# In the light turns DVE searches the next index first and decodes, finds the term and folds behind the share scans

## The chip, the cores and the metric

The kernel runs on one core of a Trainium2 chip. The metric is the device time of one execution in microseconds, lower is better; a time of a kernel is the median of several executions.

## What is computed

The inputs are x (6250 x 256), a list of 106250 edges (src, dst, sorted by dst) with one angle each, and the weights of a small attention block. Two residual blocks follow each other:

```python
def rotation_matrix(rots, idx_i, idx_j, ndim):      # edges whose ends lie under 256 act, one after the other
    def step(mat, t):
        i, j, theta = t
        ri, rj = mat[i], mat[j]
        mat = mat.at[i].set(cos(theta) * ri - sin(theta) * rj)
        mat = mat.at[j].set(sin(theta) * ri + cos(theta) * rj)
        return mat, None
    return scan(step, eye(ndim), (idx_i, idx_j, rots))[0].T

x = x + layernorm(x) @ rotation_matrix(edge_weight, src, dst, 256)
x = x + ffn(layernorm(x))     # slices by softmax, attention over 64 slices in 8 heads, projection back
```

The rotations are a strict sequence: each changes two rows of the matrix that the next one reads.

## The kernel before, in words

Five phases follow one another, each closed by a barrier of all engines: edges (find which edges act, make tables in DRAM), rotations (build the 256 x 256 matrix), tokens, slices and output. The change lies in the second half of the rotations phase.

That phase walks over the acting edges in groups of 4 x 127 ranks. The number of groups comes from the data. The first groups are applied in full, in a loop over n. What remains are "light" terms, in which one side of a rotation falls on the last row, and each of those groups is worked off by `light_turn(q, k, ahead)`, one function on each engine. `j = q * 2 + k` is the number of the turn, k picks one of two buffers. `light_groups` writes out the turns: one with ahead 4, a loop of pairs with ahead 4, and then turns with ahead 3, 2, 1 and 0. `ahead` says how many later groups still need preparing, so the last turns do less. With this data the loop runs once and there are seven turns, with ahead 4, 4, 4, 3, 2, 1 and 0.

What a group needs before its turn comes by three stages, each of which runs some turns ahead:

- Index: DVE compares the ranks with the starts of the rows (`compare_rows`, four of them, each for 128 ranks), adds the rank, limits the sum to the table and casts it to an integer (`index_i` for even turns, `later_index_i` for odd ones).
- Term: POOL gathers an offset d per rank with four indirect DMAs (`gather_d` into `gathered_d`, `gather_later` into `later_d`). DVE adds it to the index (`term_f`) and limits it (`term_i`, in `find_term_end`, which signals `term_ready`).
- Record: POOL gathers the record with four indirect DMAs (`gather_terms` into `raw`). Before that it waits for `term_ready` and for `decoded`, since `raw` is a single buffer that DVE must have read. DVE decodes it (`decode_begin`, `decode_target`, `decode_active`, `decode_end`) into `fresh` and folds it (`fold_begin`, `fold_end`) into `light[k]`.

In POOL's light turn `gather_terms` stands ahead of `gather_d` or `gather_later`. The d gathered in one turn is the one that DVE adds in the next.

The work of a turn itself goes to and fro between the engines. DVE makes `hot` for the next turn (`mark_targets`, from `fresh`), then runs two keep scans (`keep_rows`). PE makes the decay products of the next turn from `hot` and from diagonals that ACT makes of `light`, and reads the kept rows into `before_ps`. DVE multiplies these (`scaled`), ACT makes diagonals of that, PE makes the share products (`y_ps`, then `t_ps`; four matmuls each), and DVE runs the two share scans over them (`share_rows`). In turns 0, 3, 4 and 5 PE also applies a block of the last full group.

Each engine works its instructions in the order written. Within DVE the class `Chain` keeps an instruction from reading what an earlier one has not yet written: `mark` counts an instruction, `settle` waits for all that are counted, `link` does both.

Of the kernel before, what the change touches and what calls it, by code (L numbers as in the profile page):

```python
# [25 lines left out]
ALU = mybir.AluOpType  # L26
# [3 lines left out]
P = 128  # L30
# [517 lines left out]
def rotations_phase(nc, v):  # L548
# [13 lines left out]
    D, GB, K2, ROWS, LEVELS = v["D"], v["GB"], v["K2"], v["ROWS"], v["LEVELS"]  # L562
    TABLE, MAX_GROUPS, GROUP_RANKS = v["TABLE"], v["MAX_GROUPS"], v["GROUP_RANKS"]
# [3 lines left out]
    first_mask, second_mask, rank = v["first_mask"], v["second_mask"], v["rank"]  # L567
# [13 lines left out]
    with ExitStack() as ctx:  # L581
        def sb(name, shape, dt=F32):
            return ctx.enter_context(nc.sbuf_tensor(name, shape, dt))
# [7 lines left out]
        index_f = sb("index_f", [P, GB])  # L591
        index_i = sb("index_i", [P, GB], I32)
# [36 lines left out]
        share_diag = v["carve"](10 * ROOM + GB * P, P, GB, P)  # L629
        kept = v["carve"](11 * ROOM, P, K2, GB * P + 1)  # L630
        turned_m = v["carve"](0, P, K2, D)
        later_index_f = sb("later_index_f", [P, GB])
        later_index_i = sb("later_index_i", [P, GB], I32)
        later_d = sb("later_d", [P, GB], I32)
# [204 lines left out]
        def _(dve):  # L839
# [3 lines left out]
            def compare_rows(b):  # L843

                return dve.scalar_tensor_tensor(look[:, b, :], row_start[:, 1:ROWS], rank[:, b:b + 1],
                                                row_gap[:, 1:ROWS], ALU.is_le, ALU.mult,
                                                accum_out=look_sum[:, b:b + 1])
# [35 lines left out]
            def decode_target():  # L883

                dve.scalar_tensor_tensor(fresh[:, TARGET, :], second[:, :], float(-D), raw[:, :, 0],
                                         ALU.mult, ALU.add)
                return dve.tensor_scalar(active[:, :], second[:, :], second_mask[:, 0:1], first_mask[:, 0:1],
                                         ALU.mult, ALU.add)

            def decode_active():  # L890
                return dve.tensor_tensor(active[:, :], active[:, :], present[:, :], ALU.mult)

            def decode_end(group):
                dve.tensor_tensor(fresh[:, AT_TARGET:AT_OTHER + 1, :].rearrange("p c b -> p b c"),
                                  raw[:, :, 2:4], active[:, :].unsqueeze(2).to_broadcast([P, GB, 2]),
                                  ALU.mult).then_inc(decoded, 1)
# [51 lines left out]
            def fold_begin():  # L948

                return dve.scalar_tensor_tensor(spill[:, :], fresh[:, TARGET, :], float(LAST), fresh[:, AT_OTHER, :],  # L950
                                                ALU.is_equal, ALU.mult)

            def fold_end(k):
                dve.tensor_tensor(light[k][:, 0, :], fresh[:, AT_TARGET, :], spill[:, :], ALU.add)
                dve.tensor_tensor(light[k][:, 1, :], fresh[:, AT_OTHER, :], spill[:, :],
                                  ALU.subtract).then_inc(light_ready, 1)
# [14 lines left out]
            def share_rows(j, k, h):  # L971

                dve.wait_ge(share_done, j * K2 + (K2 - h))
                dve.tensor_tensor_scan(share[k][:, h, :], decay[k][:, h, :], share_ps[h],
                                       share[1 - k][:, h, GB * P - 1:GB * P], ALU.mult, ALU.add).then_inc(shared, 1)

            def light_turn(q, k, ahead):


                j = q * 2 + k  # L980
                if ahead > 0:
                    mark_targets(1 - k)
                if not (isinstance(j, int) and j == 0):

                    dve.wait_ge(carried, j)
                keep_rows(j, k, 1).then_inc(kept_ready, 1)
                keep_rows(j, k, 0)
                if ahead > 3:
                    if not isinstance(q, int):
                        c.settle()  # L990
                    compare_rows(0)
                dve.wait_ge(before_done, j + 1)
                dve.tensor_tensor(scaled[:, :], light[k][:, 1, :], before_ps, ALU.mult).then_inc(scaled_ready, 1)
                if ahead > 1:
                    c.mark(decode_begin(j + n + 2))
                    if ahead > 3:
                        compare_rows(1)
                    c.settle()
                    c.mark(decode_target())
                    if ahead > 3:  # L1000
                        compare_rows(2)
                    c.settle()
                    c.mark(decode_active())
                    if ahead > 3:
                        c.mark(compare_rows(3))
                    c.settle()
                    decode_end(j + n + 2)
                if ahead > 2:

                    if k == 0:  # L1010
                        dve.wait_ge(later_gathered, q * (16 * GB) + 16 * GB)
                        c.mark(dve.tensor_tensor(term_f[:, :], later_index_f[:, :], later_d[:, :], ALU.add))
                    else:
                        dve.wait_ge(d_gathered, (q + n) * (16 * GB) + 3 * (16 * GB))
                        c.mark(dve.tensor_tensor(term_f[:, :], index_f[:, :], gathered_d[:, :], ALU.add))
                if ahead > 3:
                    to_f = index_f if k == 0 else later_index_f
                    c.mark(dve.tensor_tensor(to_f[:, :], look_sum[:, :], rank[:, :], ALU.add))
                if ahead > 1:
                    dve.wait_ge(decoded, j + n + 3)  # L1020
                    c.mark(fold_begin())
                    c.settle()
                if ahead > 2:
                    find_term_end()
                if ahead > 3:
                    c.mark(dve.tensor_scalar(to_f[:, :], to_f[:, :], float(TABLE - 1), None, ALU.min))
                if ahead > 1:
                    fold_end(k)
                if ahead > 3:
                    c.settle()  # L1030
                    if k == 0:
                        dve.tensor_copy(index_i[:, :], index_f[:, :]).then_inc(index_ready, 1)
                    else:
                        dve.tensor_copy(later_index_i[:, :], later_index_f[:, :]).then_inc(later_ready, 1)
                if ahead > 1:
                    c.mark(dve.tensor_scalar(rank[:, :], rank[:, :], float(GROUP_RANKS), None, ALU.add))
                if not (isinstance(j, int) and j == 0):
                    dve.wait_ge(shared, j * K2)
                share_rows(j, k, 1)
                share_rows(j, k, 0)  # L1040

            n = groups(dve)
            m = light_pairs(dve)
# [982 lines left out]
```

## Time and profile before

| what | us |
|---|---|
| median of three runs | 629.97 (628.65 to 632.25) |
| the profiled execution | 633.9 |
| its span, first to last instruction | 632.1 |
| light turns, within the span | about 175 to 257 |
| DVE busy in the whole span | 428.1 |
| PE busy in the whole span | 494.1 |

The time of an execution is the span and a little around it. The light turns are about an eighth of the span. In rows of the trace, buffers that share one block of memory go by its name: `wt_sb` stands for hot, decay, share, kept and their like.

### The profile page before, as it was taken

What the parts mean: (1) busy time and instruction counts of PE and PEld (TensorE: products, weight loads), DVE (VectorE), ACT (ScalarE), POOL (GpSimd) and SP (SyncE); (2) the same over time, 40 slices, a digit from 0 to 9 for tenths busy, and PEclk for the clock granted to TensorE, in tenths of its full rate; (3) what the DMA queues carried; (4) which work ended last, traced back from release to release, by engine and by line L of the source; (5) the groups of instructions that cost most, each with busy time, mean ns of one, the idle gap of its engine ahead of it and who ended that gap; (6) DMA issues with size and microseconds to landing.
All of it is one profiled execution on the core that took longest, in us unless ns stands there. A gap on an engine that the chain in (4) does not pass through costs nothing. (4 is left out here: it accounts for less than half of the span.)

```text
span 632.1 us, 9192 instructions
## 1 busy us (share of the span) xinstructions
PE 494.1 (78%) x2079; PEld 343.1 (54%) x2079; DVE 428.1 (68%) x1123; ACT 257.1 (41%) x835; POOL 256.2 (41%) x277
## 2 busy tenths in 40 slices
PE   0823601188776777679999999999999997899997
PEld 0412400166665776445565655656556555788886
DVE  6999994677867656567878787787887756122222
ACT  0301600156552333144555545555455554333332
POOL 2000004588566630025555454554545550892000
PEclk9975955589976678688999999999999999899999
DMA  9953310000000000000000000000000000122222
GB/s 265 259 94 107 109 37 17 1 3 0 1 2 1 2 1 1 1 0 1 1 0 0 0 0 0 0 0 0 0 0 0 2 1 2 37 75 74 73 74 71
DMA packets 12281, 20.76 MB, mean 33 GB/s; under 512 B 3980, under 2 KB 10870, under 8 KB 12010
## 3 DMA queue, kind: packets, MB, share of 16 engines
q1 hardware_dynamic: 9428, 20.42, 11.8%
q0 software_dynamic: 2304, 0.10, 0.5%
q8 instruction: 8, 0.13, 0.1%
q14 instruction: 13, 0.11, 0.1%
q10 hardware_dynamic: 528, 0.00, 0.0%
HBM read 9.87 MB, written 10.65 MB: 32 GB/s over the span
## 5 line engine op out<-in xcount | busy, mean ns | idle before, releaser
L1742 PE MATMUL logit_ps<-wxs,normed_t 128*125 128x512 f32 x200 | 91.8, 602 | 3.1 <-ACT normed_t L1701 3.1
L1758 PE MATMUL zt_ps<-weights,normed 125*128 125x512 f32 x200 | 90.0, 593 | 0.0
L1975 PE MATMUL sum_ps<-q_sb,here 128*125 128x256 f32 x400 | 88.3, 384 | 1.7 <-ACT here L1955 1.7
L1975 PEld LDWEIGHTS sum_ps<-q_sb,here 128*125 128x125 f32 x400 | 76.2, 191 | 13.8 <-ACT here L1955 2.1
L1553 POOL TENSOR_TENSOR deviation<-deviation,minus_half 125x4 f32 (+1 forms) x26 | 26.3, 1010 | 114.2 <-DVE deviation L1612 114.2
L1557 POOL TENSOR_TENSOR logits<-logits,top 125x512 f32<-125x512 f32 x50 | 52.2, 1044 | 43.4 <-DVE top L1629 43.4
L1989 DVE TENSOR_TENSOR done<-sum_ps,x_sb 125x256 f32<-125x256 f32 x50 | 21.2, 424 | 70.2 <-DMA out_x<-done 53.2
L1742 PEld LDWEIGHTS logit_ps<-wxs,normed_t 128*125 128x125 f32 x200 | 37.9, 190 | 52.1 <-issue 51.2
L1758 PEld LDWEIGHTS zt_ps<-weights,normed 125*128 125x128 f32 x200 | 36.0, 190 | 35.9 <-issue 35.9
L1684 ACT ACTIVATE logits<-logits 125x512 f32<-125x512 f32 x50 | 31.5, 630 | 57.7 <-POOL logits L1557 57.7
L1720 PE MATMUL rotated_ps<-mat_t,x_t 128*125 128x256 f32 x200 | 51.0, 401 | 3.5 <-DVE deviation L1612 3.5
L1677 ACT ACTIVATE normed<-x_sb,shift,deviation 125x256 f32 (+1 forms) x50 | 27.3, 593 | 64.9 <-DVE shift L1619 64.1
L1955 ACT ACTIVATE here<-wt_sb 128x500 f32 x50 | 30.9, 621 | 55.8 <-PE sum_ps L1975 55.3
L1565 POOL TENSOR_TENSOR weights<-logits,total 125x512 f32<-125x512 f32 x50 | 51.2, 1044 | 2.3 <-PE zt_ps L1758 2.3
L1689 ACT ACTIVATE wt_sb<-wt_ps 128x125 f32 (+1 forms) x200 | 51.5, 297 | 0.0
L1720 PEld LDWEIGHTS rotated_ps<-mat_t,x_t 128*125 128x125 f32 x200 | 39.5, 199 | 21.2 <-issue 15.0
L1628 DVE TENSOR_TENSOR logits<-logit_ps,bias_bc 125x512 f32<-125x512 f32 x50 | 34.6, 691 | 21.6 <-PE logit_ps L1742 21.4
L1689 ACT ACTIVATION_READ_ACCUMULATOR wt_sb<-wt_ps (+1 forms) x200 | 46.1, 232 | 0.0
L773 POOL DMA_INDIRECT raw<-term_table,term_i x32 | 32.9, 1029 | 27.2 <-DVE term_i L873 19.3
L1384 PE MATMUL rt_ps<-wt_sb 128*128 128x128 f32 x112 | 23.9, 382 | 21.0 <-DVE wt_sb L960 15.1
L1962 POOL TENSOR_TENSOR x_sb<-x_sb,bout_bc 125x256 f32 x50 | 34.3, 737 | 13.0 <-POOLq L1792 13.0
L788 POOL MEMSET wt_sb<- 128x1024 f32 x1 | 1.0, 952 | 93.7 <-SPq L581 93.7
(293 smaller groups left out, 936.9 us busy)
## 6 DMA issues: line engine op xcount, KB each, us to landing
out_x<-done SPq DMA_DIRECT2D x50, 125.0 KB
x_sb<-in_x SPq DMA_DIRECT2D x1, 5600.0 KB
term_table<-wt_sb SPq DMA_DIRECT2D x1, 2975.0 KB
d_table<-wt_sb SPq DMA_DIRECT2D x1, 743.8 KB
x_sb<-in_x SPq DMA_DIRECT2D x1, 650.0 KB
raw<-term_table,term_i POOLq DMA_INDIRECT x36, 2.3
wt_sb<-in_L_ffn_W_x SPq DMA_DIRECT2D x1, 512.0 KB
wfx_sb<-in_L_ffn_W_fx SPq DMA_DIRECT2D x1, 512.0 KB
```

The source lines that it names most:

```text
L773: pool.indirect_dma_start(out=raw[:, b, :], out_offset=None, in_=term_table[:, :], in_offset=bass.IndirectOffsetOnAxis(ap=term_i[:, b:b + ...
L1557: pool.tensor_tensor(heads(logits[:, j, :]), heads(logits[:, j, :]), top[:, j, :].unsqueeze(2).to_broadcast([TP, H, G]), ALU.subtract).the ...
L1565: pool.tensor_tensor(heads(weights[:, j, :]), heads(logits[:, j, :]), total[:, j, :].unsqueeze(2).to_broadcast([TP, H, G]), ALU.mult).then ...
L1628: link(dve.tensor_tensor(logits[:, j, :], logit_ps[j][:, :], bias_bc[0:TP, :], ALU.add))
L1684: act.activation(logits[:, j, :], logits[:, j, :], ACT.Exp).then_inc(exps, 1)
L1689: last = act.activation(wt_sb[:, q * 2 + j, k, :], wt_ps[j][:, k * TP:(k + 1) * TP], ACT.Copy, accum_out=norm_part[:, k, bass.ds(q * 2 + j ...
L1720: last = pe.matmul(rotated_ps[:, j, :], x_t[:, m % SLOTS, j, k * TP:(k + 1) * TP], mat_t[:, k, :], start=(k == 0), stop=(k == K2 - 1))
L1742: last = pe.matmul(logit_ps[j][:, :], normed2_t[:, j, k * TP:(k + 1) * TP], wxs[:, k, :], start=(k == 0), stop=(k == K2 - 1))
L1758: last = pe.matmul(zt_ps[k][:, :], normed2[:, m % SLOTS, j, k * P:(k + 1) * P], weights[:, j, :], start=False, stop=True, skip_group_check ...
L1955: act.activation(here[:, j, :, :], wt_sb[:, t + j, :, :], ACT.Copy).then_inc(here_ready, 1)
L1962: pool.tensor_tensor(x_sb[:, t + j, :], x_sb[:, t + j, :], bout_bc[0:TP, :], ALU.add).then_inc(biased, 1)
L1975: last = pe.matmul(sum_ps[j][:, :], here[:, j, k, :], q_sb[:, k, :], start=(k == 0), stop=(k == PAIRS - 1))
```

## The change

The function touched is `light_turn` of DVE. The index search comes to stand right behind `scaled`, with its own buffer `next_f` for the sum. The two share scans come next. The decode, the term and the fold, which stood ahead of the share scans and were interleaved with the search, follow behind them, and `decode_end` now comes behind `find_term_end`. No instruction is added but for the different target of one sum, and none is removed. POOL, PE and ACT have the program that they had.

```diff
@@ light_turn of DVE
                 dve.wait_ge(before_done, j + 1)
                 dve.tensor_tensor(scaled[:, :], light[k][:, 1, :], before_ps, ALU.mult).then_inc(scaled_ready, 1)
+
+                if ahead > 3:
+                    to_f, to_i, ready = ((index_f, index_i, index_ready) if k == 0 else
+                                         (later_index_f, later_index_i, later_ready))
+                    for b in range(1, GB):
+                        last = compare_rows(b)
+                    c.link(last)
+                    c.link(dve.tensor_tensor(next_f[:, :], look_sum[:, :], rank[:, :], ALU.add))
+                    c.link(dve.tensor_scalar(to_f[:, :], next_f[:, :], float(TABLE - 1), None, ALU.min))
+                    dve.tensor_copy(to_i[:, :], to_f[:, :]).then_inc(ready, 1)
+                if not (isinstance(j, int) and j == 0):
+                    dve.wait_ge(shared, j * K2)
+                share_rows(j, k, 1)
+                share_rows(j, k, 0)
+
                 if ahead > 1:
                     c.mark(decode_begin(j + n + 2))
-                    if ahead > 3:
-                        compare_rows(1)
-                    c.settle()
-                    c.mark(decode_target())
-                    if ahead > 3:
-                        compare_rows(2)
-                    c.settle()
-                    c.mark(decode_active())
-                    if ahead > 3:
-                        c.mark(compare_rows(3))
-                    c.settle()
-                    decode_end(j + n + 2)
                 if ahead > 2:
...
-                if ahead > 3:
-                    to_f = index_f if k == 0 else later_index_f
-                    c.mark(dve.tensor_tensor(to_f[:, :], look_sum[:, :], rank[:, :], ALU.add))
                 if ahead > 1:
-                    dve.wait_ge(decoded, j + n + 3)
-                    c.mark(fold_begin())
                     c.settle()
+                    c.mark(decode_target())
                 if ahead > 2:
                     find_term_end()
-                if ahead > 3:
-                    c.mark(dve.tensor_scalar(to_f[:, :], to_f[:, :], float(TABLE - 1), None, ALU.min))
                 if ahead > 1:
+                    c.settle()
+                    c.link(decode_active())
+                    decode_end(j + n + 2)
+                    c.mark(dve.tensor_scalar(rank[:, :], rank[:, :], float(GROUP_RANKS), None, ALU.add))
+                    dve.wait_ge(decoded, j + n + 3)
+                    c.link(fold_begin())
                     fold_end(k)
...
-                if ahead > 1:
-                    c.mark(dve.tensor_scalar(rank[:, :], rank[:, :], float(GROUP_RANKS), None, ALU.add))
-                if not (isinstance(j, int) and j == 0):
-                    dve.wait_ge(shared, j * K2)
-                share_rows(j, k, 1)
-                share_rows(j, k, 0)
```

DVE, the last part of turn 0 before the change, from the sum of index and d to the second share scan (y_ps and t_ps are the share products, L974 the scans):

```order
L1012 TENSOR_TENSOR term_f<-later_index_f,later_d 128x4 [waits later_gathered]
L1018 TENSOR_TENSOR index_f<-look_sum,rank 128x4
L1020 REGISTER_ALU
L950 SCALAR_TENSOR_TENSOR spill<-fresh 128x4 [waits decoded]
L873 TENSOR_SCALAR term_i<-term_f 128x4 [waits dve_chain_4]
L1026 TENSOR_SCALAR index_f<-index_f 128x4
L954 TENSOR_TENSOR light<-fresh,spill 128x4
L955 TENSOR_TENSOR light<-fresh,spill 128x4
L1032 CAST index_i<-index_f 128x4 [waits dve_chain_4]
L1036 TENSOR_SCALAR rank<-rank 128x4
L974 SCALAR_TENSOR_TENSOR wt_sb<-wt_sb,y_ps 128x512 [waits share_done]
L974 SCALAR_TENSOR_TENSOR wt_sb<-wt_sb,t_ps 128x512 [waits share_done]
```

The same turn of DVE after the change, from the share scans (now L975) to the end of the decode (L895, which signals `decoded`):

```order
L975 SCALAR_TENSOR_TENSOR wt_sb<-wt_sb,y_ps 128x512 [waits share_done]
L975 SCALAR_TENSOR_TENSOR wt_sb<-wt_sb,t_ps 128x512 [waits share_done]
L878 REGISTER_ALU
L879 TENSOR_SCALAR present<-rank,row_start 128x4 [waits raw_gathered]
L881 COPY fresh<-raw 128x4
L882 TENSOR_SCALAR second<-raw 128x4
L1016 TENSOR_TENSOR term_f<-later_index_f,later_d 128x4 [waits later_gathered]
L886 SCALAR_TENSOR_TENSOR fresh<-second,raw 128x4 [waits dve_chain_4]
L888 TENSOR_SCALAR active<-second,second_mask,first_mask 128x4
L874 TENSOR_SCALAR term_i<-term_f 128x4
L892 TENSOR_TENSOR active<-active,present 128x4 [waits dve_chain_4]
L895 TENSOR_TENSOR fresh<-raw,active 128x4x2 [waits dve_chain_4]
```

The scans stood behind term_f and term_i and now stand ahead of them; the end of the decode, which was ahead of term_f, now follows term_i.

DVE, from the fold of turn 4 to `mark_targets` of turn 5 (L960), before the change:

```order
L950 SCALAR_TENSOR_TENSOR spill<-fresh 128x4 [waits decoded]
L60 REGISTER_ALU
L954 TENSOR_TENSOR light<-fresh,spill 128x4 [waits dve_chain_4]
L955 TENSOR_TENSOR light<-fresh,spill 128x4
L1036 TENSOR_SCALAR rank<-rank 128x4
L974 SCALAR_TENSOR_TENSOR wt_sb<-wt_sb,y_ps 128x512 [waits share_done,shared]
L974 SCALAR_TENSOR_TENSOR wt_sb<-wt_sb,t_ps 128x512 [waits share_done]
L960 TENSOR_SCALAR wt_sb<-iota_row,fresh 128x256 x4
```

And after it, from the end of the decode on (`mark_targets` is now L961):

```order
L895 TENSOR_TENSOR fresh<-raw,active 128x4x2 [waits dve_chain_4]
L1029 TENSOR_SCALAR rank<-rank 128x4
L1030 REGISTER_ALU
L951 SCALAR_TENSOR_TENSOR spill<-fresh 128x4 [waits decoded]
L60 REGISTER_ALU
L955 TENSOR_TENSOR light<-fresh,spill 128x4 [waits dve_chain_4]
L956 TENSOR_TENSOR light<-fresh,spill 128x4
L961 TENSOR_SCALAR wt_sb<-iota_row,fresh 128x256 x4
```

The share scans stood between the fold and the next `mark_targets`; now the fold stands directly ahead of it, and the scans stand ahead of the whole decode.

## Rows read from the trace of the kernel before

**Rows 1.** The page's first line.

```profile
span 632.1 us, 9192 instructions
```

**Rows 2.** Waits of 176 to 260 us; then searches of 174 to 258, by group.

```profile
POOL raw L773 <- DVE term_i L873: 11.2, 4, 2.9
...
L845 DVE SCALAR_TENSOR_TENSOR look<-row_start,rank,row_gap 128x124 f32<-128x124 f32 x14 | 4.6, 333 | 0.0
```

**Rows 3.** Timeline of POOL: start, us, instruction, [idle before <- releaser].

```profile
187.62 0.95 POOL L773 DMA_INDIRECT raw<-term_table,term_i  x1 [2.73 <-DVE term_i L873]
...
190.13 0.95 POOL L773 DMA_INDIRECT raw<-term_table,term_i  x1 [0.30 <-issue]
191.38 1.29 POOL L773 DMA_INDIRECT raw<-term_table,term_i  x1 [0.30 <-issue]
...
200.45 0.94 POOL L773 DMA_INDIRECT raw<-term_table,term_i  x1 [2.76 <-DVE term_i L873]
```

**Rows 4.** Timeline of DVE, turn 0 and term_f of turn 1.

```profile
186.30 0.16 DVE L1012 TENSOR_TENSOR term_f<-later_index_f,later_d 128x4 f32<-128x4 f32 x1 [2.01 <-DMA later_d<-d_table,later_index_i]
...
186.65 0.17 DVE L873 TENSOR_SCALAR term_i<-term_f 128x4 int32<-128x4 f32 x1
...
187.08 1.27 DVE L974 TENSOR_TENSOR_SCAN wt_sb<-wt_sb,y_ps 128x512 f32<-128x512 f32 x1
...
189.45 1.27 DVE L960 TENSOR_SCALAR wt_sb<-iota_row,fresh 128x256 f32<-128x256 f32 x4
...
199.13 0.16 DVE L1015 TENSOR_TENSOR term_f<-index_f,gathered_d 128x4 f32<-128x4 f32 x1 [3.29 <-DMA gathered_d<-d_table,index_i]
```

**Rows 5.** Timeline of PE: y products of turn 0, t products of turn 2.

```profile
184.61 1.44 PE L1402 MATMUL y_ps<-wt_sb 128*128 128x128 f32 x8
...
210.76 1.91 PE L1402 MATMUL t_ps<-wt_sb 128*128 128x128 f32 x8
```

**Rows 6.** Timeline of DVE: mark_targets of turns 2 and 3.

```profile
202.27 1.27 DVE L960 TENSOR_SCALAR wt_sb<-iota_row,fresh 128x256 f32<-128x256 f32 x4
...
215.09 1.27 DVE L960 TENSOR_SCALAR wt_sb<-iota_row,fresh 128x256 f32<-128x256 f32 x4
```

**Rows 7.** Timeline of DVE: turn 4, its scans, and the ends of turn 5.

```profile
227.91 1.15 DVE L960 TENSOR_SCALAR wt_sb<-iota_row,fresh 128x256 f32<-128x256 f32 x4
...
232.63 0.23 DVE L878 TENSOR_SCALAR present<-rank,row_start 128x4 f32<-128x4 f32 x1
...
232.84 0.16 DVE L881 TENSOR_SCALAR second<-raw 128x4 f32<-128x4 f32 x1
...
233.63 0.17 DVE L894 TENSOR_TENSOR fresh<-raw,active 128x8 f32<-128x8 f32 x1
...
234.12 0.15 DVE L955 TENSOR_TENSOR light<-fresh,spill 128x4 f32<-128x4 f32 x1
...
237.38 1.28 DVE L974 TENSOR_TENSOR_SCAN wt_sb<-wt_sb,y_ps 128x512 f32<-128x512 f32 x1 [3.03 <-PE y_ps L1402]
...
239.75 1.12 DVE L960 TENSOR_SCALAR wt_sb<-iota_row,fresh 128x256 f32<-128x256 f32 x4
...
250.06 2.44 DVE L967 TENSOR_TENSOR_SCAN wt_sb<-wt_sb,nothing 128x512 f32<-128x512 f32 x2
```

**Rows 8.** Timeline of PE: first decay products in turns 2, 4 and 5.

```profile
203.78 2.07 PE L1384 MATMUL rt_ps<-wt_sb 128*128 128x128 f32 x8 [4.82 <-DVE wt_sb L960]
...
229.30 1.66 PE L1384 MATMUL rt_ps<-wt_sb 128*128 128x128 f32 x8 [3.20 <-DVE wt_sb L960]
...
241.10 1.15 PE L1384 MATMUL rt_ps<-wt_sb 128*128 128x128 f32 x8 [2.06 <-ACT wt_sb L1245]
```

**Rows 9.** Stretches of turns 4 and 5: busy time by engine, PEclk the granted clock.

```profile
229.30:230.90 1.60, 1.60 (x10) 1.60 (x10) 1.60 (x2) 0.00 (x0) 1.30 (x2) 0.65 0.02 1
231.00:236.00 5.00, 5.00 (x20) 4.64 (x21) 2.12 (x13) 2.57 (x7) 0.01 (x1) 0.50 0.02 0
241.10:243.10 2.00, 2.00 (x17) 1.94 (x17) 2.00 (x2) 0.60 (x1) 0.00 (x0) 1.00 0.00 0
```

More of the change, by code:

```diff
@@ L631, in rotations_phase @@
         turned_m = v["carve"](0, P, K2, D)
+        next_f = sb("next_f", [P, GB])
         later_index_f = sb("later_index_f", [P, GB])
@@ L1015, in light_turn @@
                         c.mark(dve.tensor_tensor(term_f[:, :], index_f[:, :], gathered_d[:, :], ALU.add))
-                if ahead > 3:
-                    to_f = index_f if k == 0 else later_index_f
-                    c.mark(dve.tensor_tensor(to_f[:, :], look_sum[:, :], rank[:, :], ALU.add))
                 if ahead > 1:
-                    dve.wait_ge(decoded, j + n + 3)
-                    c.mark(fold_begin())
                     c.settle()
+                    c.mark(decode_target())
                 if ahead > 2:
                     find_term_end()
-                if ahead > 3:
-                    c.mark(dve.tensor_scalar(to_f[:, :], to_f[:, :], float(TABLE - 1), None, ALU.min))
                 if ahead > 1:
-                    fold_end(k)
[L1029 to L1034, printed above, removed]
-                if ahead > 1:
-                    c.mark(dve.tensor_scalar(rank[:, :], rank[:, :], float(GROUP_RANKS), None, ALU.add))
-                if not (isinstance(j, int) and j == 0):
-                    dve.wait_ge(shared, j * K2)
-                share_rows(j, k, 1)
-                share_rows(j, k, 0)
+                    c.settle()
[4 more added lines that the diff above has]
+                    c.link(fold_begin())
+                    fold_end(k)
             n = groups(dve)
```

## The prediction

> **What bounds the kernel now.** The profiled execution took 633.9 us, its span 632.1 [rows 1]; the runs shown have a median of 629.97. The change touches only the light terms, seven turns between 175 and 257 us of the span, so I read the timeline of that stretch engine by engine, and the chain of waits for it. I number the turns 0 to 6 and call T1 the moment at which DVE begins mark_targets of turn 1, and so on.
>
> The longest wait of POOL in the stretch is for term_i: 11.2 us in four waits [rows 2]. Its timeline shows why. POOL issues four gathers of raw and then four of d, and then stands until the next term index comes. From the first raw gather of one round to that of the next are 200.45 - 187.62 = 12.83 us [rows 3], the length of a turn. The round closes through DVE: the d gathers land, term_f starts 11.51 us behind the first raw gather (199.13 - 187.62), and the next raw gather 1.32 us behind term_f (187.62 - 186.30) [rows 3, 4]. It starts 0.80 us behind the end of what released it (term_i ends at 186.65 + 0.17).
>
> DVE has a second chain. Mark and keep scans lead over PE and ACT to the share products, these to the share scans, and those to the next turn. In turn 4 no d gather is waited for and the scans wait 3.03 us for PE; there the length is that of this chain: T4 is 227.91, T5 239.75, so 11.84 us [rows 7]. In turn 2 the t products end at 212.67 [rows 5]; 0.1 us for the wait (an estimate) and 1.18 for the second scan, half of 187.08 to 189.45 [rows 4], give 213.95, which is 11.7 behind T2 = 202.27 [rows 6]. So the two chains are nearly the same length, 12.8 and 11.7, and what is moved onto the second one matters.
>
> **The change, part by part.**
>
> *Index search.* Three searches and three small instructions come to stand in front of the share scans. A search takes 0.33 us [rows 2], the small ones some 0.2 each, 1.6 us in all at most. From present (232.63, right behind scaled) to the scans (237.38) DVE in turn 4 has 4.75 us [rows 7], so in each turn the wait for PE hides them: nothing. If that cover were gone they would cost 1.6 a turn. POOL gains nothing either: the index comes earlier, but its d gathers stand behind the four raw gathers, which wait for the term.
>
> *Decode, term and fold.* They now stand behind the share scans, and this is where the time goes. In turn 4 (no term) present starts at 232.63, second at 232.84, decode_end at 233.63 and the last light at 234.12, free for the next at some 234.27: 1.64 us [rows 7]. These lay under the wait for PE; now mark_targets of the next turn waits for them. With a term, term_f follows second by some 0.07 (0.28 behind present), term_i hides behind active, and rank moves under the wait for decode_end, so 1.64 stays. From term_f that leaves 1.35 to the next mark_targets and 0.96 to the end of decode_end (233.80 - 232.91, and 0.07 for term_i in between). POOL's gather of raw waits for `decoded` too, which was long there and now comes last: 0.96 + 0.80 = 1.76 from term_f to the first raw gather, where it was 1.32.
>
> *Turn 0.* Before, the d had landed at 186.30 and term_f ran at once. The y products of this turn end at 184.61 + 1.44 = 186.05 [rows 5]. The scans start at 186.15, take 2.37 for two (187.08 to 189.45 [rows 4]), present comes at 188.52, term_f at 188.80: 2.5 us late. POOL's first raw gather moves to 188.80 + 1.76 = 190.56 (2.94 late), T1 to 190.15 (0.70 late).
>
> *Turns 1 to 3.* A turn ends with the later of two: the d (first raw gather + 11.51), or its own chain (T + 11.7 + 0.28). Turn 1: 202.07 against 202.13, so T2 = 202.13 + 1.35 = 203.48, 1.21 late, and the raw gather 203.89. Turn 2: 215.40 against 215.46, T3 = 216.81 against 215.09 [rows 6], 1.72 late. Turn 3, with the same 11.7, ends at 228.79; T4 = 230.14 against 227.91, 2.23 late. The two chains run level, so neither alone would give the time back.
>
> *Turn 4.* 11.84 for its own chain and 1.64 that are covered no more: T5 = 230.14 + 13.48 = 243.62 against 239.75, 3.87 late.
>
> *Turn 5.* It holds no decode, but its PE stands differently. Turn 5 took 10.31 us (239.75 to 250.06), turn 4 11.84 [rows 7]. PE had waited 2.06 us before the decay products of turn 5 and 3.20 before those of turn 4 [rows 8]; the granted clock was 1.00 in the first (2.4 GHz), in the second 0.65 over the first 1.6 us and then 0.50 (1.2 GHz) [rows 9]. The 1.64 us of decode lengthen the wait in front of turn 5 to some 3.7 us, which is nearer to 3.20 than to 2.06, so I give turn 5 the length of turn 4: 1.53 more. The bounds are 0 and 1.53. Turn 6 is as before, since no decode stands in front of it.
>
> Sum: 3.87 + 1.53 = **5.4 us** on a span of 632.1. On the median of 629.97 that gives 635.4.
>
> *Gathers under the scans.* The fourth raw gather of this round took 1.29 us, with the keep scans of DVE beside it; the others took 0.95 [rows 3]. After the change the first raw gather starts 0.4 us behind the begin of mark_targets, so that this and the keep scans lie over the first three. The bounds are 0 and 3 x 0.34 = 1.0 a round; I take 0, because the third raw gather (190.13 to 191.08) began under mark_targets (189.45 to 190.72 [rows 4]), ran on beside the first keep scan and kept its length. The Trainium skill (SBUF — State Buffer, section "SBUF: two separate sides") says that a DVE instruction in a two-port mode, such as copies and tensor_scalar can take, keeps GpSimd from writing the descriptors of its DMAs until it ends. By that rule gathers that start under the moved work stretch; the longer fourth gather is the only row here that looks like it.
>
> **The rivals.**
> - *The clock holds in turn 5.* The order costs what I say, but PE stays at 2.4 GHz there: 3.9 us, 633.9. For it: between 2.06 and 3.20 us no row says where the loss begins. Against: the gap comes out beyond 3.20.
> - *Gathers stretch.* If the raw gathers under the scans take 1.29 each, each of the three rounds is 1.0 longer and POOL's chain decides: 5.4 + 3.0, 638.4. Against it stand the gathers under scans that kept 0.95.
> - *Not slower: the scans fit into the wait for the d.* Turn 1 waits 3.29 us for its d [rows 4], and two scans take 2.37. If in turn 0 too the share products were done that long before the d, no raw gather would slip, each later turn would begin 1.8 us earlier than now (1.35 behind term_f, where it was 3.14, from 199.13 to T2), turn 4 would give 1.64 of that back, and the time is 630. It decides at 2.4 us between share products and d; turn 0 has 0.25 (186.05 and 186.30), which speaks against it.
> - *Not slower: PE keeps its clock.* PE waited 4.82 us before the decay products of turn 2 [rows 8]; now that is some 4.4, the way from the t products over the second scan, decode and mark_targets (0.1 + 1.18 + 0.28 + 1.35 + 1.51, the last from T2 to those products). If that keeps PE at 2.4 GHz through turns 2 to 4, POOL's chain still sets T4, but turn 4 is like turn 5 (10.31), the sum 2.3, the time 632.3. Against it: 4.4 is more than the 3.20 behind which the clock fell.
> - *Faster.* The most that the reordering could give is the 1.8 us above without any later loss, little more than half of what can be told from no change. I see no mechanism for more.
>
> **How the numbers follow.** The forecast (5.4) 0.56, own range 633.5 to 637.3; clock holds in turn 5 0.19; gathers stretch 0.06; scans fit 0.09; PE keeps its clock 0.07; anything faster 0.03. What a measurement here can tell from no change is 0.5%, 3.15 us. The forecast and the stretched gathers are slower by more, 0.62, and most of the third case (633.9 lies just above 633.1), 0.13: slower 0.75. Same 0.22, faster 0.03. To hold 8 in 10 the range goes from 632.0, which leaves the scans that fit below it, to 638.0.
>
> **What would show it.** Right: in turn 0 the scans come before term_f and this moves to some 188.8; POOL's first raw gather of the next round follows decode_end by 0.8, and the round is near 13.3 us; between the second share scan and mark_targets lie 1.6 us in turn 4; PE waits over 3 us before the decay products of turn 5 and its granted clock there falls. Wrong: term_f of turn 0 stays near 186.3, or a turn grows shorter than 11.7 us while it holds decode, term and fold; or the time moves outside the stretch of the light terms, about which I say that nothing changes.

## The result

The changed kernel is slower: its median is 637.8 us where that of before is 631.11, and the ratio of the two is 1.0084 with a 95% interval of 1.005 to 1.0118, which is 5.3 us (3.2 to 7.4). The median is of four runs, of which one was disturbed; the ratio leaves that one out. The forecast was 635.4 on a base of 629.97, 5.4 us.

The span of the profiled execution is 634.2 us, only 2.1 more than before. The time has to be read by stage. From mark_targets of turn 0 to the first instruction of DVE behind the last share scan are 88.13 us (175.35 to 263.48), and before 82.54 (175.43 to 257.97): 5.59 us lie in the light turns. What follows them, 374.1 us before and 370.7 here, varied in the executions of this study between 370.7 and 375.6 for a program that is the same there. Each of the two stretches comes from one execution: the traced one of before (633.9 us) lay above all four of its runs, and the traced one of the changed kernel (636.01) was the lowest of its four. The loss itself therefore rests on the ratio, and the traces show where it lies.

Turn lengths, mark_targets to mark_targets in the timeline of DVE (of turn 5, to the keep scans of turn 6):

| kernel | 0 | 1 | 2 | 3 | 4 | 5 |
|---|---|---|---|---|---|---|
| before | 14.02 | 12.82 | 12.82 | 12.82 | 11.84 | 10.31 |
| changed, forecast | 14.72 | 13.33 | 13.33 | 13.33 | 13.48 | 11.84 |
| changed, measured | 14.49 | 13.30 | 13.43 | 13.94 | 13.36 | 11.83 |

DVE in turn 0 and at term_f of turn 1, after the change (compare [rows 4]):

```profile
185.84 1.28 DVE L975 TENSOR_TENSOR_SCAN wt_sb<-wt_sb,y_ps 128x512 f32<-128x512 f32 x1 [2.75 <-PE y_ps L1394]
...
188.21 0.21 DVE L879 TENSOR_SCALAR present<-rank,row_start 128x4 f32<-128x4 f32 x1
...
188.46 0.16 DVE L1016 TENSOR_TENSOR term_f<-later_index_f,later_d 128x4 f32<-128x4 f32 x1
...
189.25 0.17 DVE L895 TENSOR_TENSOR fresh<-raw,active 128x8 f32<-128x8 f32 x1
...
189.74 0.15 DVE L956 TENSOR_TENSOR light<-fresh,spill 128x4 f32<-128x4 f32 x1
189.84 1.14 DVE L961 TENSOR_SCALAR wt_sb<-iota_row,fresh 128x256 f32<-128x256 f32 x4
...
201.79 0.16 DVE L1019 TENSOR_TENSOR term_f<-index_f,gathered_d 128x4 f32<-128x4 f32 x1 [0.73 <-DMA gathered_d<-d_table,index_i]
```

The share scans now start at 185.84, as soon as PE has the y products, and everything else follows them: present, term_f 2.2 us later than the 186.30 of before, the end of the decode, the fold, mark_targets. In turn 1 term_f still waits 0.73 us for its d.

POOL, the raw gathers that begin a round (compare [rows 3]):

```profile
190.19 1.07 POOL L774 DMA_INDIRECT raw<-term_table,term_i  x1 [5.41 <-DVE fresh L895]
191.57 1.35 POOL L774 DMA_INDIRECT raw<-term_table,term_i  x1 [0.30 <-issue]
193.23 0.94 POOL L774 DMA_INDIRECT raw<-term_table,term_i  x1 [0.30 <-issue]
...
203.53 1.03 POOL L774 DMA_INDIRECT raw<-term_table,term_i  x1 [3.11 <-DVE fresh L895]
...
216.92 0.94 POOL L774 DMA_INDIRECT raw<-term_table,term_i  x1 [3.20 <-DVE fresh L895]
```

What releases the first raw gather of a round is no longer term_i but `fresh` of L895, the end of the decode, and it comes 0.77 us behind that end (189.25 + 0.17 to 190.19). The rounds are 13.34 and 13.39 us and were 12.83. The second raw gather takes 1.35 us.

DVE in turn 4 and at the end of turn 5 (compare [rows 7]):

```profile
230.51 1.13 DVE L961 TENSOR_SCALAR wt_sb<-iota_row,fresh 128x256 f32<-128x256 f32 x4
...
239.97 1.28 DVE L975 TENSOR_TENSOR_SCAN wt_sb<-wt_sb,y_ps 128x512 f32<-128x512 f32 x1 [4.75 <-PE y_ps L1394]
...
242.34 0.20 DVE L879 TENSOR_SCALAR present<-rank,row_start 128x4 f32<-128x4 f32 x1
...
243.80 0.15 DVE L956 TENSOR_TENSOR light<-fresh,spill 128x4 f32<-128x4 f32 x1
243.87 1.14 DVE L961 TENSOR_SCALAR wt_sb<-iota_row,fresh 128x256 f32<-128x256 f32 x4
...
255.70 2.44 DVE L968 TENSOR_TENSOR_SCAN wt_sb<-wt_sb,nothing 128x512 f32<-128x512 f32 x2
```

The scans wait 4.75 us for PE with nothing to do in the meantime, and 1.53 us of decode and fold (242.34 to 243.87) follow them. Before, the wait was 3.03 us and mark_targets came directly behind the scans.

PE at the first decay products of turns 2, 4 and 5, and the granted clock (PEclk, third value from the end) over 2 us from those of turn 5 and over 4.3 us behind them (compare [rows 8, 9]):

```profile
204.51 2.07 PE L1376 MATMUL rt_ps<-wt_sb 128*128 128x128 f32 x8 [5.33 <-DVE wt_sb L961]
...
231.88 1.64 PE L1376 MATMUL rt_ps<-wt_sb 128*128 128x128 f32 x8 [3.69 <-DVE wt_sb L961]
...
245.24 1.37 PE L1376 MATMUL rt_ps<-wt_sb 128*128 128x128 f32 x8 [3.62 <-DVE wt_sb L961]
```

```profile
245.20:247.20 2.00, 1.96 (x13) 1.97 (x13) 2.00 (x2) 0.55 (x2) 0.00 (x0) 0.71 0.00 0
...
247.20:251.50 4.30, 4.30 (x17) 3.98 (x17) 0.33 (x2) 2.08 (x7) 0.00 (x0) 0.50 0.01 4
```

PE waited 3.62 us before turn 5, where it had waited 2.06, and its clock was 0.71 in the first 2 us and then 0.50, where the first 2 us had been at 1.00.

The waits of the light turns show what was exchanged. Before (total us, number of waits, longest):

```profile
DVE wt_sb L974 <- PE y_ps L1402: 9.8, 3, 4.3
DVE term_f L1015 <- DMA gathered_d<-d_table,index_i: 6.6, 2, 3.3
...
DVE term_f L1012 <- DMA later_d<-d_table,later_index_i: 4.5, 2, 2.5
```

After:

```profile
DVE wt_sb L975 <- PE y_ps L1394: 23.6, 7, 5.0
...
POOL raw L774 <- DVE fresh L895: 15.2, 4, 5.4
...
DVE term_f L1019 <- DMA gathered_d<-d_table,index_i: 0.7, 1, 0.7
...
DVE term_f L1016 <- DMA later_d<-d_table,later_index_i: 0.7, 1, 0.7
```

DVE's wait for the y products was 9.8 us in three turns and is 23.6 in all seven; its waits for d were 11.1 us in four turns and are 1.4 in two. The wait was moved, from d to the share products, and the work that lay under the second was left without a cover.

### The profile page after: what moved, and what is told of

It is laid out like the page before. It is cut to its first block and busy times, and to the rows that moved or that the text cites. A ratio compares the mean times of both kernels' runs of the same rounds, so it can differ in the third digit from the quotient of the medians.

```text
span 634.2 us, 9195 instructions
## 1 busy us (share of the span) xinstructions
PE 490.8 (77%) x2079; PEld 342.9 (54%) x2079; DVE 429.3 (68%) x1123; ACT 257.4 (41%) x835; POOL 256.9 (41%) x277
## 5 line engine op out<-in xcount | busy, mean ns | idle before, releaser
L1734 PE MATMUL logit_ps<-wxs,normed_t 128*125 128x512 f32 x200 | 90.2, 593 | 3.0 <-ACT normed_t L1693 3.0
L1967 PE MATMUL sum_ps<-q_sb,here 128*125 128x256 f32 x400 | 86.6, 379 | 1.7 <-ACT here L1947 1.7
L1376 PE MATMUL rt_ps<-wt_sb 128*128 128x128 f32 x112 | 25.6, 403 | 25.6 <-DVE wt_sb L961 18.1
```

The lines of the kernel that those rows point to most:

```text
L1734: last = pe.matmul(logit_ps[j][:, :], normed2_t[:, j, k * TP:(k + 1) * TP], wxs[:, k, :], start=(k == 0), stop=(k == K2 - 1))
L1967: last = pe.matmul(sum_ps[j][:, :], here[:, j, k, :], q_sb[:, k, :], start=(k == 0), stop=(k == PAIRS - 1))
```

## The experiments

All ratios are against the kernel before, with 95% intervals. In the diffs SCANS stands for the two share scans with their wait, DECODE for decode, rank and fold, TERM for the sum of index and d and its limit, INDEX for the index search.

**Turn 0 as before.**

```diff
 INDEX
-SCANS
-DECODE and TERM
+if turn is 0: DECODE and TERM, SCANS
+else: SCANS, DECODE and TERM
```

> The changed kernel, but in turn 0 alone the share scans stand behind decode, term and fold again, so that POOL gets the first term some 2 us earlier. Theory (POOL's round and DVE's own chain run level, so that relief for one gives nothing): term_f of turn 0 comes near 186.3 and POOL's first raw gather near 188.1, but each of turns 1 to 3 still takes 13.3 us or so from mark_targets to mark_targets, since scans, decode, term and fold follow each other in it; T4 stays 2 us behind that of before and the whole is 4.5 to 6 us slower than before. Rival (what costs is POOL's late start): turns 1 to 3 follow POOL, T4 comes 2.5 us earlier than in the changed kernel, and the whole is some 3 us slower than before.

Ratio 1.010 (1.0059 to 1.0141). term_f of turn 0 waits for its d again, and the raw gather comes 12.56 us behind mark_targets of turn 0 (189.31 - 176.75) where the changed kernel has 14.84. Turns 1 to 3 take 12.40, 13.34 and 14.04: turn 1 uses the head start, and T4 - T0 is 54.32 us against 55.16 in the changed kernel and 52.48 before. In these traces POOL's late start is worth less than 1 us of the loss, and the 3 us (0.5%) of the rival lie under the interval: the rival is out.

**POOL relieved altogether: d gathers first.**

```diff
 def light_turn of POOL:
-    gather_terms
     gather_d or gather_later
+    gather_terms
```

> The changed kernel, but in POOL's light turn the d gathers stand ahead of the raw gathers. The index is ready some 5 us ahead of the term in a turn, so the d are there long before they are wanted and POOL's round bounds nothing any more. Theory (DVE's own chain carries scans, decode, term and fold): no wait for d is left, and yet turns 1 to 3 take 13.3 us or so as in the changed kernel; the time is that of the changed kernel within 1 us, 4.5 to 6 us slower than before. Rival (POOL's round sets the turns): they fall to 11.7 to 12 us, 4 us less in all, and the whole is within 1.5 us of before.

Ratio 1.0092 (1.006 to 1.0124). No wait for d is left. DVE in turn 1 of this kernel:

```profile
198.45 1.28 DVE L975 TENSOR_TENSOR_SCAN wt_sb<-wt_sb,y_ps 128x512 f32<-128x512 f32 x1 [2.10 <-PE y_ps L1394]
...
200.82 0.20 DVE L879 TENSOR_SCALAR present<-rank,row_start 128x4 f32<-128x4 f32 x1
...
201.08 0.15 DVE L1019 TENSOR_TENSOR term_f<-index_f,gathered_d 128x4 f32<-128x4 f32 x1
...
202.62 1.14 DVE L961 TENSOR_SCALAR wt_sb<-iota_row,fresh 128x256 f32<-128x256 f32 x4
```

Scans, present, term_f without a wait, mark_targets: nothing but DVE's own chain. Turns 1 to 3 take 12.74, 12.85 and 14.27 us, 39.86 in all, where the changed kernel has 40.67 and the one before 38.46. So POOL did set turns 1 and 2 of the changed kernel, by some 0.56 each, and my 13.33 for DVE's own chain was too long there; but the chain itself is long enough to leave the kernel as slow as it was.

**Only the term behind the scans.**

```diff
 INDEX
+DECODE
 SCANS
-DECODE and TERM
+TERM
```

> The changed kernel, but decode and fold stand ahead of the share scans, under the wait for PE, and only the term stands behind them. Theory: what the change pays for is the lost cover of decode and fold, and not that the term waits for the scans: turns lie at 12 to 12.9 us with the term, turn 4 at 11.8 and turn 5 at 10.3, T5 is within 1 us of before, and the whole is within 2 us of before (0.3%). Rival (the late term in turn 0 costs by itself, 2.5 us at POOL's first raw gather, and is carried through to the end): T4 and T5 come 2.5 us behind those of before, 2.5 us slower.

Ratio 1.0009 (0.9989 to 1.0029): no change from before. This is the pair that tells the cause, since the changed kernel at 1.0084 differs from this one only by the place of decode and fold (whose instructions also wait for each other one by one here). By the two ratios that place is worth 0.75%, 4.7 of the 5.3 us. Turn 1 of it on DVE, from the last light of the fold to the next mark_targets:

```profile
196.71 0.20 DVE L956 TENSOR_TENSOR light<-fresh,spill 128x4 f32<-128x4 f32 x1
196.83 1.27 DVE L975 TENSOR_TENSOR_SCAN wt_sb<-wt_sb,y_ps 128x512 f32<-128x512 f32 x1
...
200.28 0.16 DVE L1025 TENSOR_TENSOR term_f<-index_f,gathered_d 128x4 f32<-128x4 f32 x1 [1.02 <-DMA gathered_d<-d_table,index_i]
...
200.56 1.14 DVE L961 TENSOR_SCALAR wt_sb<-iota_row,fresh 128x256 f32<-128x256 f32 x4
```

The fold is done before the scans start, so they are followed by term_f and term_i alone, and the wait for d (1.02 us) lies behind them. Turns 1 to 4 are 12.24, 13.52, 12.52 and 12.10 us, and T5 - T0 is 63.49 where it was 64.32 before; all of that difference is turn 0 (13.11 for 14.02), and T5 - T1 is 50.38 for 50.30. The first term is late here too, 12.75 us behind mark_targets of turn 0 (13.11 in the changed kernel, 10.87 before), and nothing of that is carried to the end.

**Turn 4 alone as before.**

```diff
 INDEX
-SCANS
-DECODE and TERM
+if ahead is 2: DECODE, SCANS
+else: SCANS, DECODE and TERM
```

> The changed kernel, but in turn 4 alone (ahead 2, no term) decode and fold stand ahead of the share scans again, under the wait for PE. Theory: turn 4 takes 11.8 us and not 13.4, PE then waits some 2 us and not 3.6 before the decay products of turn 5, its granted clock holds there, and turn 5 takes 10.3 and not 11.8: together 3.2 us less than the changed kernel, 2 to 3 us slower than before. Rival (turn 5 is long for another reason than PE's wait): only the 1.6 us of turn 4 come back and turn 5 stays at 11.8.

Ratio 1.0069 (1.0042 to 1.0097). The trace does what the theory says: turn 4 takes 11.86 us, PE waits 2.06 us before turn 5, and turn 5 takes 8.65, less even than the 10.31 of before, with the granted clock at 1.00 throughout. The runs do not show as much: the time is 4.4 us over before (2.6 to 6.1), of which the expected 2 to 3 is the low end, and 1 us under the changed kernel where 3.2 was expected, within what the intervals leave open. The whole stretch of the light turns in this trace, 82.55 us, is as long as the 82.54 of before, although the runs are 4.4 us slower: a difference of a few us between two single traces is no measure of the time.

**PE kept busy ahead of turn 5.**

```diff
 def light_turn of PE, at the end:
+    if ahead == 2:
+        for _ in range(22):
+            pe.matmul(s_ps[:, 0:P], ident[:, :], ident[:, :], start=True, stop=True)
```

> The changed kernel, but PE runs 22 matmuls that nobody reads behind its work of turn 4, in the time in which it waits for turn 5. Nothing else is moved. Theory (turn 5 lost 1.5 us to PE's clock alone): turn 4 stays at 13.4 us, the granted clock stays at its upper level (2.4 GHz) into turn 5, which takes 10.3 us and not 11.8, so 1.5 us less than the changed kernel, 4 us slower than before. Rival: the length of turn 5 does not come from the clock, and it stays at 11.8 or grows by what the matmuls hold up.

PE in this kernel, and its clock in turn 5:

```profile
240.15 5.07 PE L1413 MATMUL s_ps<-ident 128*128 128x128 f32 x44
245.06 1.06 PE L1376 MATMUL rt_ps<-wt_sb 128*128 128x128 f32 x8
```

```profile
246.00:250.00 4.00, 4.00 (x35) 3.90 (x34) 0.46 (x3) 2.72 (x8) 0.00 (x0) 1.00 0.00 0
```

The unread matmuls (two records each in the trace) take 5.07 us and even hold up the decay products (245.06, 2.5 us behind T5, where 1.4 is usual). Turn 4 stays at 13.36 us, and yet turn 5 falls from 11.83 to 9.58, at a granted clock of 1.00. So what turn 5 lost in the trace was PE's clock. The ratio, 1.0087 (1.0055 to 1.0119), does not show the 2 us; 0.3% is as much as the interval spans to one side.

**The index alone, early.**

```diff
 INDEX
-SCANS
-DECODE and TERM
+DECODE
+TERM
+SCANS
```

> Only the index search is early: it stands right behind scaled, then decode, fold and term, and the share scans are last as before. POOL is as before. Theory (POOL's d gathers stand behind its raw gathers, which wait for the term, so an earlier index gives nothing): POOL's round stays at 12.8 us, T4 within 0.5 us of before, the time that of before within 0.3%. Rival (an earlier index frees POOL): the round shortens and the whole is 1.5 us or more faster than before.

Ratio 1.0038 (1.0019 to 1.0057), slower, which neither theory said. POOL's rounds are 13.24 and 13.28 us and were 12.83. The timeline shows the two keep scans of turn 1 and the fourth raw gather beside them:

```profile
190.57 2.46 DVE L968 TENSOR_TENSOR_SCAN wt_sb<-wt_sb,nothing 128x512 f32<-128x512 f32 x2
```

```profile
191.82 1.95 POOL L774 DMA_INDIRECT raw<-term_table,term_i  x1 [0.30 <-issue]
194.08 0.94 POOL L745 DMA_INDIRECT gathered_d<-d_table,index_i  x1 [0.30 <-issue]
```

The gather begins at 191.82, under the scans, which end at 193.03, and itself ends at 193.77, 0.74 us behind them, after 1.95 us. In the kernel before, the first of the two scans ran as this row shows (a window cut around it):

```profile
190.64 1.27 DVE L967 TENSOR_TENSOR_SCAN wt_sb<-wt_sb,nothing 128x512 f32<-128x512 f32 x1
```

It ended at 191.91, and the fourth raw gather, begun at 191.38, ended 0.76 behind that. The second raw gather of the changed kernel ends at 192.92, 0.75 behind a first scan that ends at 192.17 (190.89 + 1.28). A raw gather that begins under a keep scan seems to wait for the end of that scan. The scan has two operands in SBUF, so the next experiments take one of them away.

**The zero operand of the keep scans in PSUM.** Three kernels, the one before, the changed one and the one with the early index, with this edit:

```diff
-nothing[:, :].to_broadcast([P, GB * P]), kept[:, h, 0:1],
+s_ps[:, GB * P - 1:GB * P].to_broadcast([P, GB * P]), kept[:, h, 0:1],
...
+link(dve.tensor_copy(s_ps[:, GB * P - 1:GB * P], nothing[:, :]))
```

> The kernel before, but the keep scans read their zero operand from a column in PSUM and not from SBUF, so that each has one operand in SBUF and not two. Theory (a raw gather of POOL that begins while a keep scan with two operands in SBUF runs waits for the end of that scan): the fourth raw gather of a round takes 0.95 us and not 1.29, the round 12.5 us and not 12.83, T4 comes 1 us earlier; of the whole time that is 0.15%, too little to be told from none. Rival (the longer gather has nothing to do with the scans): it stays at 1.29.

> The changed kernel with the zero operand of the keep scans in PSUM. Theory: the second raw gather of a round, which begins under a keep scan and takes 1.35 to 1.75 us there, takes 0.95; the first, under mark_targets, stays at 1.03 to 1.08; the waits for d in turns 1 and 2 (0.7 us) go, and these turns fall by 0.4 to 0.5 us, while turn 3, which waits for no d, stays. In all 1 us less than the changed kernel, 0.6 to 0.8% slower than before. Rival: the second gather keeps its length.

> The kernel in which only the index search is early, with the zero operand of the keep scans in PSUM. Theory: its fourth raw gather took 1.95 us because it began under the second keep scan and waited for its end; now it takes 0.95, the round falls from 13.26 to 12.3 us, T4 comes 3 us earlier than without, and the whole is as fast as before or up to 0.3% faster, where it was 0.4% slower. Rival: the round was longer because the early index itself costs POOL something; it stays at 13.2.

The kernel before with this edit: 0.998 (0.9958 to 1.0002), its raw gathers all 0.94 us, its rounds 12.45 and 12.40. The changed kernel: the second raw gather 0.94, the rounds 12.92 and 12.98 instead of 13.34 and 13.39, turns 1 and 2 12.90 and 13.01, though turn 1 still waits 0.61 us for its d; turn 3 took 14.33 and the ratio is 1.0111 (1.0079 to 1.0143), above the 0.6 to 0.8% expected, no gain to be seen. The early index: 0.998 (0.9961 to 0.9999), and POOL there:

```profile
189.36 0.95 POOL L774 DMA_INDIRECT raw<-term_table,term_i  x1 [0.30 <-issue]
190.61 0.94 POOL L774 DMA_INDIRECT raw<-term_table,term_i  x1 [0.30 <-issue]
191.86 0.99 POOL L745 DMA_INDIRECT gathered_d<-d_table,index_i  x1 [0.30 <-issue]
...
199.33 0.94 POOL L774 DMA_INDIRECT raw<-term_table,term_i  x1 [2.72 <-DVE term_i L874]
```

All four raw gathers take 0.95 and the round is 12.47 us (186.86 to 199.33), the next 12.31. The theory of the gathers holds in all three, and the early index by itself costs and gives nothing.

**A faster version.** The early index with POOL's d gathers first; then the same with PE busy between the turns; then both with the zero operand in PSUM (in that one the unread matmuls write to w_ps):

```diff
 def light_turn of POOL:
-    gather_terms
     gather_d or gather_later
+    gather_terms
 def light_turn of PE, at the end (second and third kernel):
+    if ahead > 0:
+        for _ in range(10):
+            pe.matmul(s_ps[:, 0:P], ident[:, :], ident[:, :], start=True, stop=True)
```

> As the kernel in which only the index search is early, and in POOL's light turn the d gathers stand ahead of the raw gathers. The early index is then of use: the d land before their term is wanted, and decode, term and fold lie under the wait for PE. Theory: turns 2 to 4 fall to DVE's own chain of 11.7 us, turn 1 to 11.5, no wait for d is left, T5 comes 3.5 us earlier than before and the whole is 3.5 us (0.6%) faster than before, more if PE, which then waits less between turns, keeps its clock. Rival (POOL's eight gathers bound the turn whatever their order, or the raw gathers now come too late for the decode): turns stay at 12.5 us or more and the time is that of before.

> As the kernel with the early index and the d gathers first, and PE runs 10 matmuls that nobody reads behind its work of each turn that has a next one with decay products. Theory (in the light turns PE's clock falls in its waits between the turns and costs about 1.5 us a turn): the granted clock stays at its upper level through turns 1 to 5, these take 10.3 to 10.6 us, and the whole is another 3 to 5 us faster than the kernel without the matmuls, 7 us faster than before. Rival: the clock falls all the same, or the raw gathers of POOL, 10 us a turn, bound the turn then; less than 1.5 us gained.

> The fastest kernel so far (early index, d gathers first, PE kept busy between the turns), with the zero operand of the keep scans in PSUM; PE's unread matmuls go to another bank for it. Theory: decode waited 1.7 to 2.5 us for raw in turns 1 to 3, and the longest raw gathers took 1.94; without that the raw land 1 us earlier in each of these turns, which become up to 1 us shorter: 1 to 3 us less than without, 1.0 to 1.4% faster than before. Rival (raw is not what ends last in the turn): no change, 0.9% faster than before.

| kernel | ratio | turns 1 to 5 |
|---|---|---|
| early index, d first | 0.9952 (0.9935 to 0.997) | 12.87, 11.59, 11.96, 8.87, 11.79 |
| and PE busy | 0.9911 (0.9882 to 0.994) | 12.42, 11.17, 11.91, 8.84, 8.65 |
| and zero in PSUM | 0.9876 (0.9849 to 0.9904) | 11.64, 10.82, 11.50, 10.30, 8.65 |

The granted clock of the light turns, in windows of 176 to 248 us of the kernel before, then of the first, the second and the third of these:

```profile
176.00:248.00 72.00, 52.82 (x266) 49.50 (x267) 45.67 (x148) 27.52 (x78) 34.67 (x35) 0.72 0.03 2
```

```profile
176.00:248.00 72.00, 53.07 (x276) 49.33 (x276) 51.90 (x152) 28.12 (x79) 36.06 (x35) 0.74 0.03 2
```

```profile
176.00:248.00 72.00, 60.80 (x418) 58.30 (x418) 53.20 (x154) 28.96 (x84) 37.39 (x35) 0.88 0.03 2
```

```profile
176.00:248.00 72.00, 61.13 (x420) 58.26 (x418) 54.24 (x157) 29.25 (x84) 33.21 (x35) 0.88 0.03 2
```

The d gathers first gave what was expected (3.5 us expected, 3.0 measured). By the ratios the busy PE adds 0.4% and the PSUM operand 0.35%; the intervals of neighbours overlap, so the single steps are less sure than the whole. The busy PE was expected to give 3 to 5 us and turns 1 to 5 of 10.3 to 10.6 at the upper clock; the ratios give it 2.6 us, the granted clock rose from 0.74 to 0.88 and not to 1.00, and turns 1 to 3 stayed above 11. In the traces the light turns fall from 78.35 to 73.48 us with the busy PE and to 72.54 with the operand in PSUM. The last kernel is 1.24% faster than before, 7.8 us of 631.2. That the operand counts for more in the runs than in the traces fits the executions that were traced: for the second kernel the fastest of its six runs (623.16, median 626.02), for the third one above its median (624.1 for 623.34). With PE's clock up and no wait for d, what ends last in some turns is raw, here in turn 1 of the last kernel:

```profile
196.16 0.23 DVE L879 TENSOR_SCALAR present<-rank,row_start 128x4 f32<-128x4 f32 x1 [1.94 <-DMA raw<-term_table,term_i]
```

## Why the prediction was right

The time, the sign and the mechanism came out: 5.4 us forecast, 5.3 measured, 5.59 in the trace of the light turns. That the three lie so close is in part luck: the interval of the measurement is 3.2 to 7.4 us, single traces differ by up to 5 us in a stretch whose program is the same, and the terms missed in both directions. Turn 0 grew by 0.47 us for 0.70, turns 1 to 3 by 2.21 for 1.53, turn 4 by 1.52 for 1.64, turn 5 by 1.52 for 1.53. Point by point:

- *Index search at nothing.* Right. It lies under the wait for PE, and alone it costs nothing once the gather that it happened to push under a scan is set free (0.998 with the PSUM operand, as the order of before with it).
- *Decode, term and fold lose their cover.* This is the cause, shown by the kernel with only the term behind the scans: 1.0009 against 1.0084. The step of 1.64 us measured 1.53 in turn 4. PE's clock explains little of it in turns 1 to 4: its granted value was 0.73, 0.60, 0.73 and 0.71 there before and 0.69, 0.63, 0.68 and 0.74 after (turn 3, where it is 0.05 lower, is the one that ran over its forecast). The changed order with PE kept busy in every turn was not run.
- *POOL waits for `decoded`.* Right: the releaser changed from term_i to the end of the decode, the delay behind it was 0.77 for 0.80.
- *Turn 0.* term_f was 2.2 us late for 2.5, T1 0.4 late for 0.7. It matters less than the prediction let it seem: with turn 0 undone the loss stays, and a term that was nearly as late in another kernel cost nothing. The length of this turn also varies by itself, 14.49 here and 13.10 and 13.09 in two kernels with the same program up to turn 4, of which the first decay products ran at 2.04 us here and 1.27 there.
- *Turns 1 to 3, two chains run level.* The sum came out (40.67 for 39.99), its halves less so. POOL's round set turns 1 and 2; DVE's own chain was 12.8 there and not 13.33, since the t products ended sooner than in turn 2 of before (1.17 and 1.25 us instead of 1.91). In turn 3, where PE also applies a block, the own chain took 13.94, 0.6 over the forecast. PE's wait ahead of turn 2, which the rival with the clock put at some 4.4 us, was 5.33: the second scan began 0.35 us behind the t products and not 0.1, since the first scan was still running, and the wait for d came on top.
- *Gathers under scans at nothing.* The value was wrong: the second raw gather took 1.35, 1.36 and 1.75 us. I took the third gather of [rows 3], which kept 0.95 beside a scan, as a sign against; it had begun before the scan did, and that is the difference. In the sum it is small, since the fourth gather had been held up before. The Trainium skill (SBUF — State Buffer, section "SBUF: two separate sides") says that a DVE instruction with two SBUF inputs and a GpSimd instruction that reads SBUF share ports, and that the one that starts first holds them to its end. The traces agree for a scan that starts first: 0.74 to 0.76 us from the end of the scan to the end of the gather in three kernels, and 0.94 with one operand in PSUM. They show no scan held up by a gather that started first: the keep scan of before that began at 190.64, under the third gather (190.13 to 191.08), made up 2.45 us with the second one, and the two of turn 6, where no gather runs, took 2.44.
- *Turn 5 at half clock.* Right in kind: 11.83 for 11.84, PE's wait 3.62 for 3.7; with PE busy the turn falls to 9.58. The hit to 0.01 us is luck. The turn's length goes with the granted clock in it, but that clock does not follow from the wait in front alone, as the table shows; after waits of 3.58 us or more the turn took 11.74 to 11.95 in all three traces (the changed kernel, turn 0 as before, d gathers first), after shorter ones anything from 8.65 to 11.79.

| kernel | PE's wait ahead of turn 5, us | granted clock in turn 5 | turn 5, us |
|---|---|---|---|
| before | 2.06 | 0.83 | 10.31 |
| turn 4 alone as before | 2.06 | 1.00 | 8.65 |
| early index, d first | 2.06 | 0.71 | 11.79 |
| changed, zero in PSUM | 3.33 | 0.83 | 10.31 |
| changed | 3.62 | 0.71 | 11.83 |

The rival with the scans in the wait for d, at 0.09, named a real effect: the waits for d did fall from 11.1 to 1.4 us. The kernel with only the term behind the scans shows its price without the lost cover, and that was zero, as the rival's sum said (630).

## What to carry to other kernels

A wait is a place: what stands in front of it on its engine is free as long as the wait covers it and what stands behind it is not, so a reordering that fills one wait has to be charged for what it takes out from under another. And where an index is ready early, the gather that can use it has to be moved too; the index alone gained nothing, with the gathers swapped it was worth 0.5%. The swap without the early index was not run.

## What the runs showed of the hardware

- An indirect gather of POOL that begins under a DVE keep scan with two operands in SBUF ends 0.75 us behind that scan, for whatever remains of it (1.29 to 1.95 us in the rows shown, instead of 0.95); one that began before the scan kept its 0.95. Moving one operand to PSUM removed this in three kernels.
- Ten unread matmuls behind each turn raised the granted clock of the light turns from 0.74 to 0.88 and took 0.4% off the time by the ratios, whose intervals just overlap. Twenty-two ahead of turn 5 of the changed kernel brought that turn from 11.83 to 9.58 us in the trace, and the time did not show it (1.0087 for 1.0084).
- The same program, up to turn 4, took 14.49 us for turn 0 in one execution and 13.09 in another, at a granted clock of 0.76 and 0.87. A single trace of one kernel can't tell 1.4 us here.
